# TensorE's stream of an image convolution kernel: five written-out images become one loop

## The chip, the core and the metric

The kernel runs on one core of a Trainium2 chip. Its time is the device time of one execution, in microseconds (us), and a kernel's figure is the median of several runs. The engines of the core are TensorE (PE in the rows; its weight loads are PEld), VectorE (DVE), ScalarE (ACT), GpSimd (POOL) and SyncE (SP), which here issues all transfers.

## What is computed

The input `x` is 8 images of 64 channels, 256 x 256, f32. Two residual layers follow one another, each on group-normalised input:

```python
# --- layer 0 (conv_preact) ---
x = x + _L0_conv_ref(_gn(x), L0_conv_depthwise_weights, L0_conv_pointwise_weights, L0_conv_attention_weights, L0_conv_global_attention_weight)
# --- layer 1 (conv_preact) ---
x = x + _L1_conv_ref(_gn(x), L1_conv_w)
```

Layer 0 is a depthwise 3x3 convolution followed by three 64 x 64 channel mixes; the kernel folds all of it into one 3x3 convolution of 64 to 64 channels. Layer 1 is a 3x3 convolution of 64 to 64 channels on `sign(x)` with weights `sign(w)` times a mean for each output channel. `_gn` subtracts the mean and divides by the standard deviation of each of 32 groups of two channels over a whole image.

## The kernel before

Two row sets share the 128 partitions: partition `64 r + c` holds channel `c` of the rows of parity `r`. An image is cut into `NC = 32` chunks of 8 rows (`G = 4` pairs). The unit of work of every engine is a step: one chunk of layer 0 of image `img`, and beside it one chunk of layer 1 of image `img - 1`, which runs `LAG = 33` chunks behind. 8 images of 32 chunks make 256 steps. A ring of 39 chunks in SBUF holds `x` from its load to its store.

In one step VectorE adds the last layer-0 result (L853), normalises the next chunk (L845), adds the layer-1 result (L880 to L886), takes statistics of the next image (L716) and packs signs (L865). ScalarE splits the normalised chunk into f16 parts (L381, L385), takes signs (L402) and rounds (L411); GpSimd makes the low part (L321). At an image's last chunks VectorE also works out the next image's statistics (`stats_parts`, `stats_of_group`, `scale_of_group`).

TensorE's program is the one that the change touches. `step_one` issues about 139 matmuls, all 64 x 64 tiles of the array, through the helper at L504; `step_alone` is the same without layer 1. Each step has six places at which PE's sequencer waits for other engines' counters: `layer0_begins` (L622 to L627: high part ready, bank added out), L564 and L588 (low part), and the turns of the PSUM banks (`bank_free`, L549, and L611 to L614). The value waited for is `img * NC + a.i` plus a constant. Where both are Python numbers the value stands in the instruction; inside a loop over a register it is worked out by a register instruction first. `sem_inc(bank_turns, 1)` gives a wait an instruction to stand on. `mean_average(img)` (L461) and `gather_stats(img)` (L468) put one small f32 matmul for the statistics between matmuls of a step.

`image(img, stats)` (L677) writes the step of chunk 0 and of chunks 1 to 3, then a loop `pe.Fori(1, 7)` whose body has four steps and which runs six times (chunks 4 to 27; L684), then chunks 28 to 31. Before the change a Python loop calls it for images 1 to 7, so seven such bodies stand one behind the other in PE's instructions:

```python
            for img in range(1, NB):
                image(img, img + 1 < NB)
```

GpSimd's program already has the form that PE's takes on: `with pool.Fori(0, NB - 1) as b: image(b + 1)` with an inner loop (L328, L335), whose body is short. VectorE, ScalarE and SyncE are written out in full.

Of the kernel before, what the change touches and what calls it, by code (L numbers as in the profile page):

```python
# [43 lines left out]

def conv_preact(nc, x, att, gatt, pwT, dw, w1T, w1n, ident, same_group, members, out):
    NB, _, H, W = x.shape
    NP = H // 2
    NC = NP // G
# [69 lines left out]
    with ExitStack() as ctx:  # L118
# [3 lines left out]
        def sem(name):  # L122
            return ctx.enter_context(nc.semaphore(name))
# [80 lines left out]
        bank_turns = sem("bank_turns")  # L204
# [135 lines left out]
        def _(act):  # L340
# [48 lines left out]
            def signs(img, ch):  # L389
                n = img * NC + ch.i  # L390
                if ch.at(0):
                    act.wait_ge(mean1_rdy, img + 1)
                if n > 0:

                    act.wait_ge(pk_rdy, n if ch.at(1) else n - 1)
                pieces = taken(img, ch)
                if ch.at(0):
                    at, _, rows = pieces[0]
                    pieces = [(at, 0, 1), (at + W, 1, rows - 1)] + pieces[1:]
                for at, j, rows in pieces:  # L400
                    k = buf(ch, j)
                    ins = nc.scalar.activation(sg[:, k:k + rows, 1:W + 1], ring[:, at:at + rows * W], ACT.Sign,  # L402
                                               bias=nmean1[:, 0:1])
                ins.then_inc(sg_rdy, 1)
# [48 lines left out]
        def _(pe):  # L453
# [6 lines left out]

            def mean_average(img):  # L461

                if img >= 2:
                    pe.wait_ge(y_rdy, img * NC - LAG - 1)
                pe.wait_ge(sum_rdy, img)
                pe.matmul(psL[:, 1, 0:1], grp[:], st[:, 0:1], start=True, stop=True).then_inc(avg_rdy, 1)

            def gather_stats(img):  # L468

                if img >= 2:  # L470
                    pe.wait_ge(y_rdy, (img - 1) * NC + GROUP_STEP - LAG - 1)
                pe.wait_ge(aggr_rdy, img + 1)
                pe.matmul(psL[:, 0, 0:8], grp[:], aggr4[:].rearrange("p a k -> p (a k)"), start=True,  # L473
                          stop=True).then_inc(gath_rdy, 1)
# [156 lines left out]
            def step_alone(img, a, between=None):  # L631
                layer0_begins(img, a)
                for k in range(29):
                    if k < 13:
                        crossing_layer0(img, a, k, 1)
                    elif k >= 17:
                        crossing_layer0(img, a, k - 4, 1)
                    straight_layer0(img, a, k, 1)
                    if between is not None and k == 10:
                        between()  # L640

            def step_one(img, a, img1, u, between=None):
                layer0_begins(img, a)
                for k in range(32):
                    if k < 13:
                        crossing_layer0(img, a, k, 1)
                    elif k < 19:
                        crossing_signs(img1, u, k - 13)
                    elif k < 31:
                        crossing_layer0(img, a, k - 6, 1)  # L650
                    if k < 21:
                        straight_layer0(img, a, k, 1)
                    elif k < 24:
                        straight_signs(img1, u, k - 21)
                    else:
                        straight_layer0(img, a, k - 3, 1)
                    if between is not None and k == 10:
                        between()

            def step_signs(img, u):  # L660
                for k in range(6):
                    crossing_signs(img, u, k)
                for k in range(3):
                    straight_signs(img, u, k)

            gather_stats(0)
            pe.wait_ge(w_rdy, 2)
            pe.wait_ge(pz, 9)
# [5 lines left out]
            for i in range(NC - 4, NC):  # L674
                step_alone(0, Chunk(0, i), (lambda: gather_stats(1)) if i == GROUP_STEP else None)

            def image(img, stats):  # L677
                if img == 1:
                    step_alone(img, Chunk(0, 0), lambda: mean_average(img))
                else:  # L680
                    step_one(img, Chunk(0, 0), img - 2, Chunk(0, NC - 1), lambda: mean_average(img))
                for i in range(1, 4):
                    step_one(img, Chunk(0, i), img - 1, Chunk(0, i - 1))
                with pe.Fori(1, NC // 4 - 1) as v:  # L684
                    for q in range(4):
                        step_one(img, Chunk(v, q), img - 1, Chunk(v, q - 1))
                for i in range(NC - 4, NC):
                    step_one(img, Chunk(0, i), img - 1, Chunk(0, i - 1),
                             (lambda: gather_stats(img + 1)) if stats and i == GROUP_STEP else None)

            for img in range(1, NB):
                image(img, img + 1 < NB)

            step_signs(NB - 2, Chunk(0, NC - 1))
            mean_average(NB)
            for u in range(4):
                step_signs(NB - 1, Chunk(0, u))
# [268 lines left out]
```

## Time and profile before

| what | value |
|---|---|
| median of 3 runs | 1995.01 us (1993.03 to 1996.35) |
| the profiled execution: its own time | 1996.35 us |
| its span, first to last instruction | 1994.5 us |
| PE busy | 1849.1 us (93%), 35558 matmuls |
| PE weight loads busy | 1526.5 us (77%) |
| VectorE busy | 1588.3 us (80%) |
| ScalarE busy | 1276.5 us (64%) |
| mean granted clock of TensorE | 0.997 |
| transfers, HBM | 194 GB/s over the span |

The rows use these names: PE and PEld as above, an added q (PEq, PEldq, POOLq) for instructions of an engine's sequencer such as waits, register work and branches, which don't count as busy. "[1.78 <-issue]" behind a row of the timeline is the time for which that part of the engine had stood idle before, and what the profile takes to have ended it; "issue" means that it found no counter that ended it. The instruction queues among the DMA queues bring program code.

### The profile page before, as it was taken

What the parts mean: (1) busy time and instruction counts of PE and PEld (TensorE: products, weight loads), DVE (VectorE), ACT (ScalarE), POOL (GpSimd) and SP (SyncE); (2) the same over time, 40 slices, a digit from 0 to 9 for tenths busy, and PEclk for the clock granted to TensorE, in tenths of its full rate; (3) what the DMA queues carried; (4) which work ended last, traced back from release to release, by engine and by line L of the source; (5) the groups of instructions that cost most, each with busy time, mean ns of one, the idle gap of its engine ahead of it and who ended that gap; (6) DMA issues with size and microseconds to landing.
All of it is one profiled execution on the core that took longest, in us unless ns stands there. A gap on an engine that the chain in (4) does not pass through costs nothing.

```text
span 1994.5 us, 81584 instructions
## 1 busy us (share of the span) xinstructions
PE 1849.1 (93%) x35558; PEld 1526.5 (77%) x35558; DVE 1588.3 (80%) x2508; ACT 1276.5 (64%) x1367; POOL 535.4 (27%) x279
## 2 busy tenths in 40 slices
PE   0099999999999999999999999999999999999876
PEld 0099999999777778888799987777777778778633
DVE  4555567888888888888888888888888888888787
ACT  2145547776676667667667767677677667777554
POOL 0033333322222223223222322233232223332100
PEclk9999999999999999999999999999999999999999
DMA  9923356999899988989899888898888986555366
GB/s 204 200 76 84 84 127 166 228 226 228 211 229 229 228 214 217 231 227 229 202 234 228 227 217 223 222 228 224 221 226 227 229 209 157 149 149 153 99 169 169
DMA packets 315109, 388.92 MB, mean 195 GB/s; under 512 B 23744, under 2 KB 286016, under 8 KB 314944
## 3 DMA queue, kind: packets, MB, share of 16 engines
q1 hardware_dynamic: 314944, 386.70, 78.1%
q8 instruction: 107, 1.75, 0.4%
q14 instruction: 58, 0.48, 0.1%
HBM read 252.39 MB, written 134.22 MB: 194 GB/s over the span
## 4 chain that ended last, share of the span: by engine, by line
issue 46%; PE 33%; POOL 13%; SPq 3%; DVE 3%; ACT 1%; DMA 1%; POOLq 1%; DVEq 0%; ACTq 0%
PE psA L504 28%; POOL xl L321 13%; PE psB L504 5%; SPq L269 3%; DVE ring L880 1%; DMA ring<-in_x 1%; DVE pk L865 1%; DVE psL L882 1%; ACT rnd L411 0%; POOLq L318 0%; SPq L276 0%; POOLq L328 0%; ACT xh L385 0%; DVE bnt L716 0%; ACT xn L381 0%
## 5 line engine op out<-in xcount | busy, mean ns | idle before, releaser
L504 PE MATMUL psA<-xh,W 64*64 64x256 f16 (+1 forms) x19456 | 1619.7, 360 | 18.6 <-ACT xh L385 17.2
L504 PEld LDWEIGHTS psA<-xh,W 64*64 64x64 f16 x19456 | 1108.8, 106 | 177.8 <-issue 30.6
L504 PE MATMUL psA<-xl,W 64*64 64x512 f16 (+1 forms) x9984 | 1110.4, 360 | 1.6 <-issue 1.6
L321 POOL TENSOR_TENSOR xl<-xc,xn 128x1024 f16<-128x1024 f32 (+2 forms) x264 | 532.6, 2019 | 1282.1 <-ACT xn L381 1282.1
L504 PEld LDWEIGHTS psA<-xl,W 64*64 64x64 f16 x9984 | 617.8, 107 | 94.9 <-issue 4.6
L504 PE MATMUL psB<-pk,W 64*64 64x512 f16 (+3 forms) x5568 | 618.8, 342 | 29.1 <-DVE pk L865 23.9
L381 ACT ACTIVATE xn<-xc 128x1024 f16<-128x1024 f32 (+2 forms) x264 | 272.1, 1034 | 543.8 <-DVE xc L845 543.8
L385 ACT ACTIVATE xh<-xc 64x1024 f16<-64x1024 f32 (+1 forms) x528 | 543.1, 1031 | 9.4
L853 DVE SCALAR_TENSOR_TENSOR ring<-psA,columns,ring 128x1024 f32<-128x1024 f32 x256 | 328.4, 1283 | 275.7 <-PE psA L504 275.5
L504 PEld LDWEIGHTS psB<-pk,W 64*64 64x64 f16 x5568 | 323.1, 106 | 89.6 <-issue 57.0
L716 DVE BATCH_NORM_STATS2 bnt<-ring 128x6 f32<-128x512 f32 x512 | 326.3, 682 | 75.2 <-DMA ring<-in_x 73.5
L402 ACT ACTIVATE sg<-ring,columns 128x1024 f16<-128x1024 f32 (+2 forms) x270 | 294.8, 1097 | 12.6 <-DVE columns L832 7.3
L865 DVE SCALAR_TENSOR_TENSOR pk<-sg 128x520 f16<-128x520 f16 (+2 forms) x264 | 213.7, 812 | 16.3 <-ACT sg L402 15.8
L411 ACT ACTIVATE rnd<-psB,columns 128x512 f32<-128x512 f32 x256 | 175.8, 687 | 64.1 <-PE psB L504 58.4
L845 DVE TENSOR_SCALAR xc<-ring,columns 128x1024 f32<-128x1024 f32 (+2 forms) x262 | 208.5, 798 | 4.3 <-POOL xl L321 4.3
L880 DVE SCALAR_TENSOR_TENSOR ring<-rnd,columns,ring 128x512 f32<-128x512 int16 x256 | 191.2, 747 | 15.5 <-ACT rnd L411 14.5
L886 DVE SCALAR_TENSOR_TENSOR ring<-psL,columns,ring 128x512 f32<-128x512 f32 x256 | 192.3, 751 | 9.1
L882 DVE SCALAR_TENSOR_TENSOR psL<-rnd,psB 128x512 f32<-128x512 int16 x256 | 176.3, 689 | 0.0
L504 PE MATMUL psA<-xn,W 64*64 64x512 f16 (+1 forms) x512 | 103.5, 375 | 0.0
L473 PE MATMUL psL<-aggr,grp 128*128 128x8 f32 x16 | 3.3, 280 | 58.8 <-DVE aggr L797 58.8
L473 PEld LDWEIGHTS psL<-aggr,grp 128*128 128x128 f32 x16 | 2.6, 203 | 61.9 <-DVE aggr L797 59.0
L504 PEld LDWEIGHTS psA<-xn,W 64*64 64x64 f16 x512 | 31.9, 107 | 2.2 <-issue 0.2
(71 smaller groups left out, 98.7 us busy)
## 6 DMA issues: line engine op xcount, KB each, us to landing
ring<-in_x SPq DMA_DIRECT2D x896, 256.0 KB, 4.6
out_y<-ring SPq DMA_DIRECT2D x512, 256.0 KB, 3.5
ring<-in_x SPq DMA_DIRECT2D x32, 512.0 KB, 13.9
pk<-in_w1T SPq DMA_DIRECT2D x2, 144.0 KB, 8.0
rnd<-in_w1n SPq DMA_DIRECT2D x2, 144.0 KB, 7.8
grp<-in_same_group SPq DMA_DIRECT2D x1, 64.0 KB, 6.2
rnd<-in_dw SPq DMA_DIRECT2D x2, 2.2 KB, 5.7
rnd<-in_att SPq DMA_DIRECT2D x1, 16.0 KB, 2.1
```

The source lines that it names most:

```text
L321: ins = nc.gpsimd.tensor_tensor(xl[:, slot:slot + rows, 1:W + 1], xc[:, j:j + rows], xn[:, k:k + rows, 1:W + 1], ALU.subtract)
L381: ins = nc.scalar.activation(xn[:, k:k + rows, 1:W + 1], xc[:, j:j + rows], ACT.Copy)
L385: ins = nc.scalar.activation(xh[o0:o1, slot:slot + rows, 1:W + 1], xc[i0:i1, j:j + rows], ACT.Copy)
L402: ins = nc.scalar.activation(sg[:, k:k + rows, 1:W + 1], ring[:, at:at + rows * W], ACT.Sign, bias=nmean1[:, 0:1])
L504: mm = pe.matmul(bank[out0:out0 + C, c0:c1], weights[src0:src0 + C, :], src[src0:src0 + C, slot:slot + rows, width[0]:width[0] + width[1]] ...
L716: ins = nc.vector.bn_stats(bnt[:, ds(2 * s + g, 1), :].rearrange("p a s -> p (a s)"), src[:, 512 * g:512 * g + 512])
L845: ins = nc.vector.tensor_scalar(xc[:, j:j + rows], ring[:, at:at + rows * W], mean0[:, 0:1], rstd0[:, 0:1], ALU.subtract, ALU.mult)
L853: nc.vector.scalar_tensor_tensor(out=here, in0=psA[:, ch.par, :], scalar=osc[:, 0:1], in1=here, op0=ALU.mult, op1=ALU.add, accum_out=acc[: ...
L865: ins = nc.vector.scalar_tensor_tensor(out=pk[:, slot:slot + rows], in0=sg[:, k:k + rows, HW:PW], scalar=PACK, in1=sg[:, k:k + rows, 0:HPW ...
L880: nc.vector.scalar_tensor_tensor(out=here[:, :, HW:W], in0=sumb, scalar=wmean[:, 0:1], in1=here[:, :, HW:W], op0=ALU.mult, op1=ALU.add)
L882: nc.vector.scalar_tensor_tensor(out=left, in0=sumb, scalar=-PACK, in1=psB[:, ch.par, 0:G * HW].rearrange("p (s w) -> p s w", s=G), op0=AL ...
L886: nc.vector.scalar_tensor_tensor(out=here[:, :, 0:HW], in0=left, scalar=wmean[:, 0:1], in1=here[:, :, 0:HW], op0=ALU.mult, op1=ALU.add).th ...
```

## The change

TensorE's images 2 to 6 are no longer five written-out bodies. Image 1 and image 7 stay as they are, and between them one body stands in an outer register loop of five passes (`pe.Fori(0, NB - 3)`), inside which the inner loop over chunks stays. The image number is then `b + 2`, a register expression, in all waits of these images. In `mean_average` and `gather_stats` the first wait gets an instruction of its own (`pe.sem_inc(bank_turns, 1)`), and the two tests on `img` say the same as before for a number and are true for a register. The matmuls, their order, and all other engines are unchanged.

```diff
--- before.py
+++ after.py
@@ -460,15 +460,17 @@
 
             def mean_average(img):
 
-                if img >= 2:
+                if not (isinstance(img, int) and img < 2):
                     pe.wait_ge(y_rdy, img * NC - LAG - 1)
+                    pe.sem_inc(bank_turns, 1)
                 pe.wait_ge(sum_rdy, img)
                 pe.matmul(psL[:, 1, 0:1], grp[:], st[:, 0:1], start=True, stop=True).then_inc(avg_rdy, 1)
 
             def gather_stats(img):
 
-                if img >= 2:
+                if not (isinstance(img, int) and img < 2):
                     pe.wait_ge(y_rdy, (img - 1) * NC + GROUP_STEP - LAG - 1)
+                    pe.sem_inc(bank_turns, 1)
                 pe.wait_ge(aggr_rdy, img + 1)
                 pe.matmul(psL[:, 0, 0:8], grp[:], aggr4[:].rearrange("p a k -> p (a k)"), start=True,
                           stop=True).then_inc(gath_rdy, 1)
@@ -675,7 +677,7 @@
                 step_alone(0, Chunk(0, i), (lambda: gather_stats(1)) if i == GROUP_STEP else None)
 
             def image(img, stats):
-                if img == 1:
+                if isinstance(img, int) and img == 1:
                     step_alone(img, Chunk(0, 0), lambda: mean_average(img))
                 else:
                     step_one(img, Chunk(0, 0), img - 2, Chunk(0, NC - 1), lambda: mean_average(img))
@@ -688,8 +690,10 @@
                     step_one(img, Chunk(0, i), img - 1, Chunk(0, i - 1),
                              (lambda: gather_stats(img + 1)) if stats and i == GROUP_STEP else None)
 
-            for img in range(1, NB):
-                image(img, img + 1 < NB)
+            image(1, True)
+            with pe.Fori(0, NB - 3) as b:
+                image(b + 2, True)
+            image(NB - 1, False)
 
             step_signs(NB - 2, Chunk(0, NC - 1))
             mean_average(NB)
```

## Rows read from the trace of the kernel before

**Rows 1.** The page: busy times of PE and DVE, busy tenths, granted clock

```profile
PE 1849.1 (93%) x35558; PEld 1526.5 (77%) x35558; DVE 1588.3 (80%) x2508; ACT 1276.5 (64%) x1367; POOL 535.4 (27%) x279
...
PE   0099999999999999999999999999999999999876
...
PEclk9999999999999999999999999999999999999999
```

**Rows 2.** The page: DMA queues (packets, MB, share of 16 engines)

```profile
q8 instruction: 107, 1.75, 0.4%
```

**Rows 3.** Windows: five passes of an inner loop, then eight written-out steps

```profile
core 0: us, PE busy (x) PEld busy (x) DVE busy (x) ACT busy (x) POOL busy (x), PEclk, DMA share, GB/s
583.00:721.70 138.70, 138.70 (x2786) 104.34 (x2778) 117.66 (x182) 97.84 (x101) 41.28 (x21) 1.00 0.91 227
496.00:554.70 58.70, 56.56 (x1113) 42.96 (x1108) 51.20 (x94) 39.67 (x46) 16.40 (x10) 1.00 0.85 216
```

**Rows 4.** Source L684, 580 to 722 us: the inner loop's own instructions

```profile
engine op xcount: duration ns min/median/max, first and last start us, forms
L684 PEldq COMPARE_BRANCH  x6: 76/208/218, 583.0 to 721.8; - x6
L684 PEldq FUSED_REGOPS  x5: 44/44/44, 583.3 to 694.3; - x5
```

**Rows 5.** Source L627, 717 to 731 us: starts of two written-out steps

```profile
L627 PEldq EVENT_SEMAPHORE  x2: 51/51/51, 721.9 to 728.9; - x2
```

**Rows 6.** DMA, instruction queue: 356:496 (inner loop), 496:583, 722:811 us

```profile
q8 instruction: 1, 0.02, 0.1%
...
q8 instruction: 12, 0.20, 1.0%
...
q8 instruction: 14, 0.23, 1.2%
```

**Rows 7.** Timeline, PEld: six halts with no wait in the code

```profile
572.09 0.11 PEld L504 LDWEIGHTS psA<-xl,W 64*64 64x64 f16 x2 [0.51 <-issue]
...
578.95 0.11 PEld L504 LDWEIGHTS psA<-xh,W 64*64 64x64 f16 x2 [0.43 <-issue]
...
776.83 0.10 PEld L504 LDWEIGHTS psA<-xl,W 64*64 64x64 f16 x1 [0.68 <-issue]
...
790.18 0.35 PEld L504 LDWEIGHTS psA<-xl,W 64*64 64x64 f16 x7 [1.90 <-issue]
...
1244.74 0.58 PEld L504 LDWEIGHTS psA<-xh,W 64*64 64x64 f16 x16 [1.86 <-issue]
...
1693.17 0.10 PEld L504 LDWEIGHTS psA<-xl,W 64*64 64x64 f16 x1 [0.46 <-issue]
```

**Rows 8.** DMA, instruction queue: 787.4:788.8, 1242:1243.4, 583:583.4 us in turn

```profile
q8 instruction: 1, 0.02, 5.6%
...
q8 instruction: 1, 0.02, 5.7%
...
q8 instruction: 1, 0.02, 20.9%
```

**Rows 9.** Timeline, PEld: first weight load of images 3 to 6

```profile
753.41 1.16 PEld L504 LDWEIGHTS psA<-xh,W 64*64 64x64 f16 x34 [1.78 <-issue]
...
980.59 1.56 PEld L504 LDWEIGHTS psA<-xh,W 64*64 64x64 f16 x34 [2.29 <-issue]
...
1207.36 0.72 PEld L504 LDWEIGHTS psA<-xh,W 64*64 64x64 f16 x22 [1.95 <-issue]
...
1433.44 0.61 PEld L504 LDWEIGHTS psA<-xh,W 64*64 64x64 f16 x20 [1.55 <-issue]
```

**Rows 10.** Timeline: what comes before image 2's first matmul

```profile
521.99 0.94 DVE L845 TENSOR_SCALAR xc<-ring,columns 128x1280 f32<-128x1280 f32 x1
522.97 1.36 ACT L381 ACTIVATE xn<-xc 128x256 f16<-128x256 f32 x2 [3.71 <-DVE xc L845]
524.36 2.74 ACT L385 ACTIVATE xh<-xc 64x256 f16<-64x256 f32 x4
...
527.25 1.51 PE L504 MATMUL psA<-xh,W 64*64 64x512 f16 x36 [1.31 <-ACT xh L385]
```

**Rows 11.** Timeline, PEld: third step (chunk 2) of images 2, 5, 6

```profile
542.56 1.04 PEld L504 LDWEIGHTS psA<-xh,W 64*64 64x64 f16 x24 [1.28 <-issue]
...
1221.88 1.04 PEld L504 LDWEIGHTS psA<-xh,W 64*64 64x64 f16 x24 [0.45 <-issue]
...
1448.15 0.82 PEld L504 LDWEIGHTS psA<-xh,W 64*64 64x64 f16 x20 [0.64 <-issue]
```

**Rows 12.** Source L318: GpSimd's wait values, inner (FUSED) and outer (ALU) loop

```profile
L318 POOLq FUSED_REGOPS  x126: 86/86/98, 327.5 to 1834.0; - x126
L318 POOLq ALU_OP  x67: 32/32/49, 123.7 to 1861.8; - x67
```

**Rows 13.** Source L611 and L626: PE's wait values inside its inner loops

```profile
L611 PEldq ALU_OP  x180: 32/32/32, 339.3 to 1971.3; - x180
...
L626 PEldq ALU_OP  x90: 32/36/42, 125.8 to 1829.3; - x90
```

## The prediction, made before the changed kernel ran

> **What bounds the kernel now.** I read the page first: PE is busy 93% of the span, nine tenths or more in nearly every slice up to the last image's tail, and its granted clock is full throughout [rows 1]. So a stall of PE costs its length, unless PE would have waited there anyway. The windows come next [rows 3]. Five passes of an inner loop take 138.7 us for 20 steps, 6.94 us a step, with PE busy all the time. Eight written-out steps between two inner loops take 58.7 us, 7.34 us a step, with PE idle for 2.1 us. At an image's edge VectorE and ScalarE are the late ones: the first normalised chunk leaves VectorE at 522.9, ScalarE splits it until 527.1, and PE starts image 2 at 527.25 after 1.31 us idle [rows 10]. The weight loads ahead of images 3 to 6 stand idle for 1.78, 2.29, 1.95 and 1.55 us [rows 9]; their mean of 1.89 us is a cover for whatever PE's sequencer does there. A second, smaller wait can follow two steps later: 1.28 us in image 2, 0.45 and 0.64 in images 5 and 6 [rows 11].
>
> What is late ahead of PE itself is its program. The instruction queue brings 107 packets, 1.75 MB, so 16.4 KB a block [rows 2]. While an inner loop runs its six passes only one block comes; outside it 12 or 14 do [rows 6], so 13 to 15 an image. The loop's body has 2778 / 5 = 556 weight loads and as many matmuls, the eight written-out steps 1108 [rows 3]. Of some 13.5 blocks the loop body thus holds a third, 4.5, and they stay in the engine: each repeat takes 208 ns at the branch and fetches nothing [rows 4, 6]. Ahead of the program the fetcher is hardly one block: six times PE stops where the code has no wait, for 0.43 to 1.90 us, 5.84 in all [rows 7], and each time a block has just come. The stop that ended at 790.18 has its packet after 787.4, and that of 1244.74 after 1242.0; each packet took 1.25 us (5.6% of 16 engines in 1.4 us) [rows 8]. From a block's start to PE's next weight load pass 2.7 us.
>
> **What goes and what comes.** Four written-out bodies go. Nothing on PE's array goes with them: matmuls and order are the same. What comes:
>
> 1. Four jumps back from the end of an image to its start (five passes). The target is 13.5 blocks behind. The trace shows 4.5 blocks kept and nothing longer, so the price lies between nothing and a fetch. I take the fetch, because in 139 us of an inner loop the fetcher used no room to run ahead: one packet [rows 6], and starved soon after it [rows 7]. A store with room for 13 blocks would not have. The inner loop's first jump back, at 583.0, is followed by a packet within 0.4 us [rows 4, 8], so a fetch begins some 0.2 us after a jump. One block: 0.2 + 2.7 = 2.9 us. The block behind it has to come too, and the fetcher has been one block ahead at best, so I take two in a row: 5.8 us.
>
> 2. What covers it. At a jump PE still has queued matmuls: branch, register work and wait of a repeat take 0.6 us with PE busy and no idle time over 0.4 us in rows of that loop (138.70 of 138.70 busy) [rows 3]; I take 0.5. The wait for ScalarE covers 1.9 [rows 9], as VectorE and ScalarE go on during the fetch. Of the wait two steps later, only images 5 and 6 of the four show one, 0.45 and 0.64 [rows 11], on average some 0.2 above the usual pace. Net for an edge: 5.8 - 0.5 - 1.9 - 0.2 = 3.2 us, four edges 12.8 us. With one block it is 0.3 an edge, 1.2 in all. With two blocks that come as late as the worst row could make them (4.5 us each, from a jump to a packet that queues 2 us behind the image's transfers), it is 6.4 an edge, 26 us. Without the cover of ScalarE's wait the four would cost 20 us. If the target is kept, nothing.
>
> 3. Register work for the waits. The written-out steps of images 2 to 6 now work out their values, and in the inner loop a value hangs on two registers. GpSimd shows what that makes: 32 ns `ALU_OP`s in its outer loop, 86 ns `FUSED_REGOPS` in the inner [rows 12], where PE has 32 to 36 ns today [rows 13]. PE's loops have some ten such values a pass. 10 x 54 ns = 0.54 us more in 27.7 us of an inner pass, 30 passes, is 16 us if none of it were hidden, and 40 written-out steps with three new values of 0.1 us each (instruction and its gap) 12 us more. I take 0: a loop step (6.94 us) is no longer than a written-out one without any register work (721.9 to 728.9, 7.0) [rows 3, 5], although ten values, a 208 ns branch and their gaps stand in a pass. The sequencer works them off while PE's queue runs. If that cover were half gone, 14 us.
>
> 4. The two new wait instructions (51 ns each like L627's [rows 5], 10 in all) stand behind queued matmuls, too: 0, at most 0.5 us. Behind them on PE wait only the small matmul and the rest of the step.
>
> 5. The six halts of rows 7. Five of them, 0.51 + 0.43 + 0.68 + 1.90 + 1.86 = 5.4 us, lie in images 2 to 6. They come where a block's border meets busy transfers. With one body the borders fall at the same place of every image, so this can go either way: the two of image 2 in all five images (5 x 0.94 = 4.7) is about what there is now. I take no change; bounds -5.4 and +5.
>
> The bytes fetched don't shrink: a block comes whenever a border is passed, loop or not. Nothing else in the program gets shorter, so no gain is due except by point 5.
>
> The Trainium skill (Runtime: NRT & Kernel Launch, Instruction fetch mechanics) says that TensorE's instruction memory holds 2048 instructions, is refilled in blocks of 256 strictly in order, and that a taken branch to a block that isn't there stalls until it is fetched. By that rule a body of over 3300 instructions is never there at the jump back, and the inner one, of some 1150, always is; the trace agrees with the second half, one packet in six passes. The same section calls the refill mostly hidden; here the trace differs, with six halts of up to 1.90 us. By the rule the sum would keep point 1 as it is, and by "mostly hidden" it would drop the 5.8 us and end at no change, where rival A ends.
>
> **The sum.** 12.8 us + 0 + 0 + 0. The profiled execution took 1996.35 us for a span of 1994.5, 1.3 above the median of 1995.0; against its own time the changed kernel takes 2009.2, against the median 2007.8. I say 2008 us, 0.65% slower.
>
> **Rivals.**
>
> A. The edge is covered: the target is kept, or one block alone must come and 2.9 us against 2.6 of cover leaves 1.2 us in all. For it: one packet after a jump is all that the inner loop shows. Against it: the fetcher's short lead. 1995 to 1997.
>
> B. Register work decides. It shows when a pass of the inner loop grows over 27.75 us, and needs the sequencer's slack to be used up: a step has 139 weight loads and 139 matmuls in 6.94 us, one instruction in 25 ns, so there may be little of it. With half of point 3 and the fetches: 12.8 + 14 = 27, so 2022 us. Late packets at the edges (point 2's upper bound) give 2021 as well. Against it: equal steps with and without register work.
>
> C. It ends faster: the one body has its block borders where no transfer crowds them, so the five halts of images 2 to 6 go (-5.4 us), and the jump back costs 0 to 0.3 an edge. 1990 to 1991 us. It wins only while an edge costs under 1.35 us. For it: images 4 and 6 have no such halt today. Against it: it needs two things at once, and a fetch of two blocks alone is 3.2 an edge.
>
> **How the numbers follow.** Forecast (one to two and a half blocks' worth exposed, 3 to 20 us over) 60%; A 16%; B 16%; C 8%. A change of under 0.2%, 4 us, can't be told from none here. Of the forecast's chance about 3 points lie within 4 us. So slower 73%, same 19%, faster 8%. The range must hold 8 in 10: from A's lower end, 1994, to B's, 2022.
>
> **What would show it.** At the head of images 3 to 6 PE's idle time grows from 1.55 to 2.29 to some 5 us and isn't ended by ScalarE; packets of the instruction queue stand there, two close together, and their total stays near 107. Between two inner loops lie 58.7 us plus 3. Inner passes stay at 27.75 us, with `FUSED_REGOPS` of about 86 ns in the place of `ALU_OP`s; if they grow, point 3 is wrong. If PE starts image 3 at ScalarE's signal as now, point 1 is wrong. The forecast fails, too, if halts like those of rows 7 become more or fewer by over 5 us.

## The result

The changed kernel takes 2029.97 us (median of 4 runs, 2027.94 to 2032.43) against 1994.02 us (median of 4, 1992.54 to 1996.35): ratio 1.018, 95% interval [1.0163, 1.0198]. It is slower, as forecast, but by 36 us where 13 were forecast, and outside the range that ended at 2022. Its profiled execution took 2029.57 us for a span of 2027.7; the spans differ by 33.2 us.

### The profile page after: what moved, and what is told of

The parts are those of the page before. It is cut to its first block, busy times and chain, and to the rows that moved or that the text cites. A ratio compares the mean times of both kernels' runs of the same rounds, so it can differ in the third digit from the quotient of the medians.

```text
span 2027.7 us, 81845 instructions
## 1 busy us (share of the span) xinstructions
PE 1860.5 (92%) x35558; PEld 1553.1 (77%) x35558; DVE 1590.1 (78%) x2508; ACT 1276.7 (63%) x1367; POOL 535.9 (26%) x279
## 4 chain that ended last, share of the span: by engine, by line
PE 80%; DVE 8%; SPq 4%; DMA 3%; issue 3%; ACT 1%; DVEq 0%; ACTq 0%
PE psA L506 69%; PE psB L506 11%; DMA ring<-in_x 3%; SPq L269 3%; DVE ring L884 1%; DVE ring L857 1%; DVE bnt L720 1%; DVE psL L886 1%; DVE pk L869 1%; DVE xc L849 1%; SPq L263 1%; DVE aggr L799 1%; DVE ring L890 1%; ACT rnd L411 1%; ACT xh L385 0%
## 5 line engine op out<-in xcount | busy, mean ns | idle before, releaser
L506 PEld LDWEIGHTS psA<-xh,W 64*64 64x64 f16 x19456 | 1132.5, 107 | 205.0 <-issue 58.6
```

The lines of the kernel that those rows point to most:

```text
L506: mm = pe.matmul(bank[out0:out0 + C, c0:c1], weights[src0:src0 + C, :], src[src0:src0 + C, slot:slot + rows, width[0]:width[0] + width[1]] ...
```

## The profile after

The page of the changed kernel answers [rows 1, 2]: PE is busy a little longer with the same matmuls, the granted clock is below 0.9 in two of the 40 slices, and the instruction queue brings 118 packets of one block each.

```profile
PE 1860.5 (92%) x35558; PEld 1553.1 (77%) x35558; DVE 1590.1 (78%) x2508; ACT 1276.7 (63%) x1367; POOL 535.9 (26%) x279
...
PE   0099999999999989999899998999899999999876
...
PEclk9999999999999999999999998999899999999999
...
q8 instruction: 118, 1.93, 0.5%
```

The sources of L694, the outer loop (five closing branches, the last of them not taken), and of L686, the inner loops, answer [rows 4]. The three numbers are the shortest, median and longest in ns:

```profile
L694 PEldq COMPARE_BRANCH  x5: 67/5943/6167, 749.9 to 1688.5; - x5
...
L686 PEldq FUSED_REGOPS  x42: 44/105/121, 329.4 to 1855.5; - x42
L686 PEldq ALU_OP  x42: 32/32/32, 357.0 to 1882.9; - x42
L686 PEldq COMPARE_BRANCH  x42: 76/208/242, 357.1 to 1883.0; - x42
```

The same instruction, a compare and a branch, takes 208 ns where its target is kept and some 6 us where it isn't. Five passes of an inner loop still take 138.7 us with PE busy throughout; this window answers the first of [rows 3]:

```profile
582.90:721.60 138.70, 138.70 (x2781) 106.30 (x2777) 117.07 (x181) 97.92 (x100) 41.38 (x20) 1.00 0.90 227
```

At the head of images 3 to 6 the weight loads stop twice, and each pair stands where [rows 9] have one wait of 1.55 to 2.29 us:

```profile
756.21 1.07 PEld L506 LDWEIGHTS psA<-xh,W 64*64 64x64 f16 x18 [5.03 <-issue]
...
760.68 0.98 PEld L506 LDWEIGHTS psA<-xh,W 64*64 64x64 f16 x16 [3.40 <-issue]
...
991.79 1.07 PEld L506 LDWEIGHTS psA<-xh,W 64*64 64x64 f16 x18 [5.02 <-issue]
...
995.43 0.97 PEld L506 LDWEIGHTS psA<-xh,W 64*64 64x64 f16 x16 [2.56 <-issue]
...
1225.32 1.07 PEld L506 LDWEIGHTS psA<-xh,W 64*64 64x64 f16 x18 [5.29 <-issue]
...
1229.25 0.97 PEld L506 LDWEIGHTS psA<-xh,W 64*64 64x64 f16 x16 [2.86 <-issue]
...
1459.68 1.07 PEld L506 LDWEIGHTS psA<-xh,W 64*64 64x64 f16 x18 [5.02 <-issue]
...
1463.90 0.98 PEld L506 LDWEIGHTS psA<-xh,W 64*64 64x64 f16 x16 [3.16 <-issue]
```

The first halts sum to 20.4 us where the waits of before sum to 7.6, so 12.8 us more; the second halts, all new, sum to 12.0 us. Between the two lie only 18 weight loads. The third part is in the windows at each head, which begin with the end of the first halt or up to 1.4 us ahead of it and take in the second. These four are of the changed kernel; the granted clock stands third from the right:

```profile
core 0: us, PE busy (x) PEld busy (x) DVE busy (x) ACT busy (x) POOL busy (x), PEclk, DMA share, GB/s
756.30:766.50 10.20, 7.25 (x81) 5.47 (x85) 2.70 (x6) 3.40 (x5) 2.06 (x1) 0.50 0.92 250
991.80:998.60 6.80, 4.67 (x56) 3.68 (x56) 3.19 (x5) 3.10 (x3) 2.07 (x1) 0.50 1.07 284
1223.90:1234.20 10.30, 6.45 (x69) 4.83 (x73) 4.12 (x8) 3.42 (x4) 2.07 (x1) 0.50 0.98 249
1459.40:1469.70 10.30, 7.29 (x81) 5.54 (x85) 3.23 (x7) 3.91 (x5) 2.06 (x1) 0.50 0.96 254
```

The kernel before has one such place outside its tail, a window behind the longest idle time of [rows 9]:

```profile
981.30:984.70 3.40, 3.40 (x44) 2.48 (x36) 3.33 (x7) 1.51 (x2) 0.40 (x1) 0.50 0.95 275
```

PE is busy for 25.7 us at half clock (1.2 GHz), 3.4 before. Work done at half clock takes twice as long, so this costs 12.8 us against 1.7, some 11 us more. The sum 12.8 + 12.0 + 11.1 = 35.9 is 2.7 over the difference of the spans. The profile's page says where: PE is busy for 11.4 us more with the same matmuls, which bears out the clock's part, and idle for 21.8 us more, where the idle times of the weight loads gave 24.8; 11.4 and 21.8 make the 33.2 us. Of those 3 us, 1.1 are the small waits of [rows 11], which are gone from images 5 and 6.

The instruction queue's packets at the first jump are in the windows 751.3:752 and 757.7:759.2 us of the changed kernel. Two packets come 1.4 us and more after the branch began at 749.9, and the next only 1.8 us after it had ended at 755.9:

```profile
q8 instruction: 2, 0.03, 37.8%
...
q8 instruction: 1, 0.02, 5.4%
```

## Experiments

All are held against the kernel before, run on the same chip.

**Register work alone.** The outer loop is replaced by five written-out images whose number sits in a register:

```diff
-            with pe.Fori(0, NB - 3) as b:
-                image(b + 2, True)
+            number = pe.alloc_register("image_number")
+            for k in range(2, NB - 1):
+                pe.reg_mov(number, k)
+                image(pe.snap(number, min_val=2, max_val=NB - 2), True)
```

Expected: 

> No outer loop: the five images stand written out, but their image number comes from a register, so every wait value is worked out as in the changed kernel (8 FUSED_REGOPS and 9 ALU_OP in an inner body, some 24 ALU_OP in the written-out steps). Theory F (the 36 us are the four jumps back and what follows each of them): 1994 to 1999 us, COMPARE_BRANCH of the inner loops 208 ns as before, inner passes 27.75 us. Rival R (register work is exposed, the fetch is mostly covered): 16 to 28 us of the 36, so 2010 to 2022.

Measured: 1992.96 us (11 runs; before 1994.72), ratio 0.9995 [0.9984, 1.0005]. Its inner loop has the slower register instructions, as the source of L686 shows, and costs nothing measurable:

```profile
L686 PEldq FUSED_REGOPS  x42: 44/105/121, 327.6 to 1820.6; - x42
L686 PEldq ALU_OP  x42: 32/32/32, 355.3 to 1848.0; - x42
L686 PEldq COMPARE_BRANCH  x42: 76/208/237, 355.4 to 1848.1; - x42
```

So all 36 us belong to the jumps back and what follows them. The rival of exposed register work falls.

**One jump in place of four.** The loop takes in two images:

```diff
-            with pe.Fori(0, NB - 3) as b:
+            with pe.Fori(0, 2) as b:
                 image(b + 2, True)
-            image(NB - 1, False)
+            for img in range(4, NB):
+                image(img, img + 1 < NB)
```

Expected: 

> The outer loop takes in images 2 and 3 alone (one jump back), images 4 to 6 are written out with constant values. Theory F: 8 to 9 us for the one jump, 2001 to 2004 us. Rival R: two of five images have register work, 40% of 36, so 2008 to 2009. Rival K (a fixed price of having any such loop, or of where the code lies): 2025 to 2030.

Measured: 2004.86 us, ratio 1.0049 [1.0035, 1.0063], 7 to 13 us for one jump by the interval. The median is 0.9 us over what was expected. Four jumps at 9 us make the 36, and neither rival's figure is reached: the price goes by the jump.

**The head at a block's start.** The outer loop's first instruction is put at the first of the 256 places of an instruction block. In the changed kernel it stands some 46 places ahead of a block's end, as counted from the program and the halts:

```diff
-            with pe.Fori(0, NB - 3) as b:
+            with nc.Fori(0, NB - 3, engines=[mybir.EngineType.PE], head_slot={mybir.EngineType.PE: 0}) as b:
```

Expected: 

> The changed kernel with the outer loop's first instruction at the start of an instruction block in place of some 46 instructions ahead of a block's end. Theory F with two blocks in a row: the second halt (3.0 to 3.6 us between weight loads, about 4 us after the first) goes, the first stays at 5.1; with less time at half clock 3 to 5 us an edge less, 2010 to 2018 us. Rival: the jump's price is one lump that doesn't hang on the block's border: 2027 to 2032.

Measured: 2011.47 us, ratio 1.0084 [1.007, 1.0097]. Of 36 us, 19 are gone. The source of L694 in this kernel, with the entry into the loop as a sixth branch:

```profile
L694 PEldq COMPARE_BRANCH  x6: 67/5230/5842, 524.7 to 1670.7; - x6
```

Its timeline at image 3's head shows the first halt nearly as long as in the changed kernel, and 0.15 us in the place of the second:

```profile
756.01 1.56 PEld L506 LDWEIGHTS psA<-xh,W 64*64 64x64 f16 x34 [4.43 <-issue]
759.22 0.23 PEld L506 LDWEIGHTS psA<-xl,W 64*64 64x64 f16 x2 [0.15 <-issue]
```

And its window there has the clock at half for 3.4 us, in the place of 10.2 (at image 4's head it is 7 us, in the place of 6.8):

```profile
756.70:760.10 3.40, 3.40 (x44) 2.50 (x36) 1.79 (x3) 1.69 (x2) 1.69 (x1) 0.50 1.04 230
```

So the second halt is the block behind the target's, and with the clock time that it brings it was half of the price.

**The head in the middle of a block.** The same with `head_slot` 128.

Expected: 

> The changed kernel with the outer loop's head in the middle of an instruction block (128 instructions to its end, some 3 us of work; 256 with the head at its start, some 46 in the changed kernel). Theory F (the block behind is only asked for once the target is entered, and takes 4.5 to 5 us): a second halt of 1 to 2 us an edge, so between the two runs: 2015 to 2023 us. Rival (the second halt is an accident of one place): 2009 to 2013 or 2027 to 2032.

Measured: 2012.36 us, ratio 1.0103 [1.0084, 1.0121]; before in its runs 1992.24. This is below what was expected and in the range of the rival, for which the second halt is an accident of one place; its interval overlaps the last one's. The halt at the first border didn't come; instead there is one at a later border, 11.5 us behind the head (in the timeline of image 3), and another, of 1.56 us, some 7 us behind that. Images 5 and 6 have such a pair too, image 4 has none:

```profile
754.64 1.33 PEld L506 LDWEIGHTS psA<-xh,W 64*64 64x64 f16 x34 [4.49 <-issue]
...
766.14 0.11 PEld L506 LDWEIGHTS psA<-xh,W 64*64 64x64 f16 x3 [1.53 <-issue]
```

Some 3 us of work (128 instructions), a part of it at half clock, were enough to hide the block behind, but in three of the four images the later ones came late. Why it is the later borders that pay was not settled.

**A prefetch hint at the head of each pass.** The same loop with a hint for its closing branch:

```diff
-            with pe.Fori(0, NB - 3) as b:
+            with nc.Fori(0, NB - 3, engines=[mybir.EngineType.PE], hint_back_edge=True) as b:
```

Expected: 

> The changed kernel with a prefetch hint for the outer loop's closing branch at the head of each pass; all else equal. Theory F: the target's block is asked for ahead of the jump, so COMPARE_BRANCH falls from 5943 ns to a few hundred and the first halt to ScalarE's wait (1.5 to 2.3 us); the second halt stays or shrinks. 2000 to 2016 us. If the hint is dropped at the inner loop's branches: 2027 to 2032, COMPARE_BRANCH still about 5900 ns. Rival R: no change, 2030.

Measured: 2028.3 us, ratio 1.0169 [1.0155, 1.0183], outside what theory F gave and as good as nothing gained. But something has changed. In the source of L694 the branch takes 4.2 us and not 5.9:

```profile
L694 PEldq BRANCH_PREFETCH_HINT  x5: 40/40/50, 523.8 to 1452.0; - x5
...
L694 PEldq COMPARE_BRANCH  x5: 76/4174/4632, 749.4 to 1681.3; - x5
```

In the timeline at image 3's head the first halt is shorter by 1.5 us than the changed kernel's, and the second longer by 0.5:

```profile
754.15 0.61 PEld L506 LDWEIGHTS psA<-xh,W 64*64 64x64 f16 x17 [3.49 <-issue]
758.64 1.03 PEld L506 LDWEIGHTS psA<-xh,W 64*64 64x64 f16 x17 [3.88 <-issue]
```

Over the four heads the first halts sum to 14.0 us (20.4 without the hint) and the second to 14.9 (12.0). And a halt is new where the loop ends and the branch isn't taken; the changed kernel has none over 0.41 us there:

```profile
1688.78 0.10 PEld L506 LDWEIGHTS psA<-xl,W 64*64 64x64 f16 x1 [2.82 <-issue]
```

**A late hint.** The loop is written by hand so that the hint can stand a third into chunk 31, 4.6 us ahead of the jump (`mark` puts it there); once with the head where it was, once at a block's start (only this one has the `addr_align` line):

```diff
...
+                             mark if i == NC - 1 and not isinstance(img, int) else None)
...
+            pe.addr_align(256, offset=0, max_nops=0)
+            nc.br("images_loop", engines=only)
+            with nc.body("images_loop", valid_engines=bass.OrderedEngineSet(only)):
+                image(nc.snap(number, min_val=0, max_val=NB - 4) + 2, True)
+                nc.regs_alu(number, number, 1, op=ALU.add)
+                pe.br_lt(number, NB - 3, on_true="images_loop", on_false="images_end").branch_hint(hint[0])
```

Expected, head where it was: 

> As the changed kernel, with the same late hint but the head where it was, some 46 instructions ahead of a block's end. Theory F: first halt gone, second (the block behind) stays at 3 to 4 us net and starts earlier, some clock loss: 4 x 3 to 6 us, 2006 to 2018. If the hint brings nothing: 2027 to 2032.

Expected, head at a block's start: 

> The changed kernel with the outer loop's head at the start of an instruction block and a prefetch hint for the closing branch a third into chunk 31, some 5 us ahead of the jump. Theory F: the block is there at the jump, COMPARE_BRANCH falls from 5.2 to 5.9 us to under 1 us, PE starts images 3 to 6 at ScalarE's signal, the clock doesn't fall: 1993 to 1999 us, no slower than before. If the hint is dropped at the block border between it and the jump, or brings nothing: 2009 to 2013 as with the head at a block's start alone.

Measured: 2026.4 us, ratio 1.0179 [1.0162, 1.0196], and 2005.38 us, ratio 1.0067 [1.0054, 1.0081]. In the second kernel the source rows of the hint (L682) and the branch (L708) are

```profile
L682 PEldq BRANCH_PREFETCH_HINT  x5: 31/31/50, 742.7 to 1650.9; - x5
...
L708 PEldq COMPARE_BRANCH  x5: 76/3212/4007, 747.3 to 1655.6; - x5
```

and the instruction queue has, in the window 747.3:751.4, from the first branch to behind it:

```profile
q8 instruction: 1, 0.02, 2.0%
```

No block came between hint and jump at any of the four jumps; it was fetched after the jump as before. Only one packet came then, where the kernel with the head at a block's start and no hint has two, and the branch is 2 us shorter. Theory F's expectations for the hint fail in all three kernels: that a hint 4.6 us ahead fetches the block was wrong. The last of them is the fastest kernel with all four jumps, and slower than before. A part of what it loses is at the loop's end, in the timeline of its weight loads 7.3 us behind the branch that isn't taken:

```profile
1662.88 0.12 PEld L506 LDWEIGHTS psA<-xh,W 64*64 64x64 f16 x1 [3.94 <-issue]
```

Behind this halt the clock is at half for some 7 us. The other late-hint kernel has one of 2.74 us there; the changed kernel and the one with its head at a block's start have none. So in these runs the hint takes 2 us off each jump and costs a halt where the branch isn't taken; why was not settled.

**A pause without a fetch.** The kernel before, where PE waits at the heads of images 3 to 6 for one more chunk:

```diff
-                pe.wait_ge(xh_rdy, n + 1)
+                pe.wait_ge(xh_rdy, n + (2 if a.at(0) and 3 <= img <= 6 else 1))
```

Expected: 

> The kernel before, fully written out, but at the heads of images 3 to 6 PE waits for the high part of chunk 1 as well as chunk 0, a pause of some 7 us in the place of 1.6 to 2.3, with no fetch in it. Theory F with the clock as a part of the price: the granted clock falls to half for 3 to 10 us at each of the four heads, as in the changed kernel (10.24 us at three, 6.83 at one), and the time is 4 x (5 + 2 to 5) more, 2020 to 2034. Rival (the clock falls through the fetching, not through the pause): no fall, 2012 to 2016.

Measured: 2022.19 us, ratio 1.0153 [1.0138, 1.0169]. The instruction queue brings 107 blocks as before; the timeline at the head of image 3 shows a pause of 7 us that ScalarE ends:

```profile
757.99 2.78 PE L504 MATMUL psA<-xh,W 64*64 64x512 f16 x36 [6.99 <-ACT xh L385]
```

The windows around the heads of images 3 and 4 have the clock at half:

```profile
755.20:762.00 6.80, 4.01 (x53) 3.56 (x56) 2.71 (x5) 2.61 (x3) 2.07 (x1) 0.50 0.91 230
987.30:994.10 6.80, 3.20 (x46) 2.94 (x49) 3.51 (x6) 3.17 (x3) 2.07 (x1) 0.50 0.89 228
```

At the other two heads it is at half for as long. The 36 matmuls behind the pause take 2.78 us, where [rows 10] have 1.51 at full clock. So the clock falls without a fetch: PE standing still is enough here.

**A body of 9 blocks.** The kernel before, its inner loops with 3 passes of 8 steps in the place of 6 of 4:

```diff
-                with pe.Fori(1, NC // 4 - 1) as v:
-                    for q in range(4):
+                with pe.Fori(1, NC // 4 - 1, 2) as v:
+                    for q in range(8):
                         step_one(img, Chunk(v, q), img - 1, Chunk(v, q - 1))
```

Expected: 

> The kernel before with the inner loop's body of 8 steps and 3 passes in the place of 4 steps and 6, in images 1 to 7: 9 instruction blocks a body, 14 jumps back in all, none beside a wait for ScalarE. If 9 blocks are not kept (theory F): every jump costs 5 to 13 us, 2065 to 2170 us, and COMPARE_BRANCH has a median over 4 us. If they are kept, and only 13.5 are not: 1992 to 1998 us and a median of about 208 ns.

Measured: 2108.77 us, ratio 1.0582 [1.0563, 1.0601]. 116 us for 14 jumps is 8.3 us each, far from any image's edge. Its source of L684:

```profile
L684 PEldq COMPARE_BRANCH  x21: 76/4559/5870, 387.2 to 1962.6; - x21
```

Its page has for the instruction queue:

```profile
q8 instruction: 293, 4.80, 1.0%
```

293 blocks came where 107 did: a body of 4.5 blocks is kept, one of 9 is fetched anew in every pass. Fourteen repeats of 9 blocks, and 4.5 more in the first pass of each of seven images, would be some 158 more; 186 came, two more a jump. The changed kernel, too, has more than the 107 to which its total was to stay near: 118, of which the kernel with register work alone explains one (108).

**The jump away from the image's head.** The outer loop is turned by four steps, so that it jumps between chunks 3 and 4, with its head at a block's start:

```diff
+            head(2)
+            with nc.Fori(0, NB - 3, engines=[mybir.EngineType.PE], head_slot={mybir.EngineType.PE: 0}) as b:
+                tail(b + 2, True)
+                head(b + 3)
+            tail(NB - 1, False)
```

`head` is chunks 0 to 3 of `image`, `tail` the rest.

Expected: 

> The outer loop turned by four steps: a pass runs chunks 4 to 31 of one image and chunks 0 to 3 of the next, head at the start of an instruction block, so the four jumps fall between chunks 3 and 4, where PE waits for nobody. To be held against the loop whose jump falls at the image's head, also at a block's start (1.0084 of before, 2011 us). If ScalarE's wait at the head covers 1.5 to 2.3 us of the fetch and the waits after it some more: each jump costs 1.9 to 2.5 us more, 1.012 to 1.0135, 2016 to 2021 us. If nothing was covered there: 1.008 to 1.009.

Measured: 2015.33 us, ratio 1.0104 [1.0088, 1.0121]. Against the jump at the image's head (1.0084) that is 4 us for four jumps, 1 us each, less than the cover of 1.9 to 2.5, and the two intervals overlap. By the times alone the cover isn't shown, but the traces show it. The source of L698 has the branches, and the timeline of the weight loads has image 3's head and the jump behind it:

```profile
L698 PEldq COMPARE_BRANCH  x6: 78/4541/4786, 555.3 to 1703.8; - x6
...
755.26 1.16 PEld L506 LDWEIGHTS psA<-xh,W 64*64 64x64 f16 x34 [2.15 <-issue]
...
787.09 1.16 PEld L506 LDWEIGHTS psA<-xh,W 64*64 64x64 f16 x34 [3.90 <-issue]
```

The heads of images 3 to 6 wait again, for 2.15, 2.33, 2.46 and 2.22 us, and the jumps halt for 3.87 to 4.13 us beside that. Together this is 25.0 us, where the jump at the head has 18.2 for both (4.18 to 4.92 an edge): the wait lies inside the halt there. In both kernels a jump's halt is the branch less a constant, 0.9 us at the head and 0.7 here, whether or not PE would have waited. The turned loop loses less than the whole wait because its branches are shorter, 4.5 to 4.8 us against 5.1 to 5.8; the two packets of a branch took 2.1 to 3.1 us together, 3.8 to 4.3 there.

## Why the prediction missed

**The body is not kept, and the jump back fetches (point 1): right.** The packets behind each jump, the branches of 5.9 us and the body of 9 blocks show it. The Trainium skill (Runtime: NRT & Kernel Launch, Instruction fetch mechanics) puts TensorE's instruction memory at 2048 instructions; the trace agrees, since 4.5 blocks of 256 are kept and 9 are not.

**The price of one block (point 1): the step that failed.** It was sized at 2.9 us, 0.2 from the jump to the packet and 2.7 from the packet to the next weight load. The first number came from a packet that stood within 0.4 us of an inner loop's first jump, at 583.0, to a block that was there; it said nothing of a jump to a missing one. In the changed kernel the packets start 1.4 us after the jump, two of them take longer (37.8% of 16 engines in 0.7 us, 2.1 us each), and the branch ends after 5.9 us. The second block's packet starts 1.8 us after the branch has ended, and its halt ends 4.8 us after it. So 5.9 + 4.8 = 10.7 us for the two blocks, less the 0.9 us or so of work between them, where 5.8 us was forecast. That two blocks come one behind the other was right, and depends on where the head stands in its block. But they aren't the two packets that come during the branch: the block behind the target is a third. What the other of the two is, no run shows; with a hint it doesn't come.

**The cover (point 2): right, half a microsecond short at most.** Queued matmuls and ScalarE's wait together were put at 2.4 us. Branch 5.9 against PEld idle 5.0 leaves 0.9 for the queue, and the 1.9 us wait of before is in the first halt, as the turned loop shows. The net of the first halt is 12.8 / 4 = 3.2 us an edge. By coincidence that is the forecast's figure for the whole edge, two blocks included; the second halts add 3.0.

**The granted clock: missing, the other step that failed.** No term of the sum held it. From about the end of the first halt it is at half for 6.8 to 10.3 us, and it takes 2.8 us an edge. Of the 23 us that the forecast lacks, the second halts are 12.0 and the clock is 11.1. The pause without a fetch shows that standing still is enough. The profile of before had one such window, 3.4 us behind the wait of 2.29 us, that the prediction's reading of "full throughout" in slices of 50 us passed over.

**Register work (point 3): right at 0**, by the run that has it alone; bounds of 16 and 12 us fall. **The new waits (point 4)** are in that run, too. **The halts at block borders (point 5): no change, right to within 1 us.** Images 2 to 6 now have a pair each, at the same place of the image; image 3's are, in the timeline of the changed kernel's weight loads:

```profile
806.24 0.11 PEld L506 LDWEIGHTS psA<-xh,W 64*64 64x64 f16 x2 [0.53 <-issue]
...
813.65 0.14 PEld L506 LDWEIGHTS psA<-xh,W 64*64 64x64 f16 x6 [0.99 <-issue]
```

The five pairs sum to 6.2 us, where the halts of [rows 7] in images 2 to 6 sum to 5.4.

**The rivals.** Rival A (the edge is covered) falls with the halts. Rival B named 2022 us with register work as its cause; the size was nearer than the forecast's, the cause was wrong. Its other half, late packets of 4.5 us each, came near the measured 5.9 and 4.8, and with the clock's 11 us on its 26 gives 37; but it, too, held nothing for the clock. Rival C didn't come: the head at a block's start shows that placing matters, but by what follows the jump.

## What to carry to other kernels

A rolled loop cost nothing here while its body was kept near the engine, and some 9 us a jump once it wasn't (4 to 5 us with the head at a block's start or middle); compare the body's instructions with bodies that the trace shows to be kept before rolling, and count the block that the head stands in and the one behind it. Register arithmetic for wait values hid behind queued matmuls. Where PE is to stand still for several us, look for what the granted clock does behind the pause, in windows of a few us and not in the page's slices, and add it to the sum.

## What was not expected of the hardware

A branch's own row carries the fetch: 208 ns or 5.9 us for the same instruction. A branch hint 4.6 us ahead of the jump fetched nothing ahead and yet shortened the jump by 2 us, with one packet in the place of two, and all three kernels with a hint halt for 2.7 to 3.9 us where the loop is left. With a head at a block's middle, halts of 1.3 to 2.1 us moved to borders some 12 and 19 us behind the head, in three of four images. And at the heads of the changed kernel, of the one with its head at a block's start and of the one with the pause, PE stood still for 3.7 to 7.8 us, and 3.4 to 10.3 us at half clock followed or overlapped it each time; the wait at image 4's head of before, 1.84 us of PE, had 3.4 us of it, while PE's 3.44 us at the first jump of the turned loop had none.
